# Expert MLP on one core: biases folded into the weights and the residual, token rows stored as fp16 parts, a longer run per partition at the end

## The diff under test

- A token's row is written as two fp16 parts (scaled by 32), 128 words for both. The row's channel 0 is replaced by the constant 1. A normalised row sums to zero, so row 0 of each w1 is subtracted from all its rows by a product with a constant matrix on TensorE (fp32), and b1 takes the place of row 0, written by one small transfer per expert. w1 is loaded whole into the arena that the attention has left, and is split by ScalarE (high) and VectorE (low) out of PSUM.
- The gates form a matrix (tokens x experts), are turned to experts x tokens, multiplied by b2, and added into `x2` before the tiles.
- The bias products leave both layers of the tile loop, and GpSimd and ScalarE split only w2 (eight pieces, not sixteen).
- In the tile loop the transposes are two fp16 products; one ScalarE copy takes both parts; gelu stays on ScalarE; the high part of h moves to VectorE; the weighing of the low result part moves to ScalarE. Rows have 12 buffers, not 6, and the gate and id are read from the row's buffer without a copy.
- At the end partition p holds four neighbouring tokens, so a run in DRAM has 2 KB and not 512 B; the output goes out in four stores and not eight.

```diff
@@ -74,8 +75,7 @@
...
     tri = p[:, None] < p[None, :]
-    sel = S * ((p % E)[:, None] == np.arange(E)[None, :]) * (p < 3 * E)[:, None]
-    return np.concatenate([tri, np.ones((P, P)), np.repeat(sel, P, axis=1)], 1).astype(np.float16)
+    return np.concatenate([tri, np.ones((P, P)), np.eye(P)], 1).astype(np.float16)
@@ -89,12 +89,12 @@
...
     put("ones", 1.0)
+    put("less0", S * (np.eye(P) - (p == 0)[:, None]))
     put("hm", head[:, None] == head[None, :])
...
     put("jt", np.arange(TAB)[None, :])
-    put("part", (p // E)[:, None] == np.arange(3)[None, :])
     put("pad", (K * NTOK + np.arange(2 * E)[None, :] * P + p[:, None]).astype(np.uint32).view(np.float32))
@@ -148,10 +148,15 @@
...
         bf = sb("bf", F + C)
-        bs = sb("bs", F + C, F16)
-        bpart = [sb(f"bpart{i}", F + C, F16) for i in range(3)]
-        csh = sb("csh", (2 + E) * P, F16)
-        trih, onesh, selh = csh[:, 0:P], csh[:, P:2 * P], csh[:, 2 * P:(2 + E) * P]
+        bhl = sb("bhl", 2 * F, F16)
+        csh = sb("csh", 3 * P, F16)
+        trih, onesh, identh = (csh[:, i * P:(i + 1) * P] for i in range(3))
+        xsb = sb("xs", XS * ROW)
+        xs = [xsb[:, i * ROW:(i + 1) * ROW] for i in range(XS)]
+        xsh = xsb[:].bitcast(F16)
+        xsh = [xsh[:, i * 2 * ROW:i * 2 * ROW + 2 * P] for i in range(XS)]
+        m01a = sb("m01", K * NT * E)
+        m01f = m01a[:].rearrange("p (r t e) -> p r t e", r=K, e=E)
         st = sb("st", NT * 6)
@@ -173,14 +178,19 @@
...
         ar_ln.again()
+        w1s = [ar_ln(F) for _ in range(E)]
+        ar_ln.again()
         w1t = [ar_ln(2 * F, F16) for _ in range(U)]
-        xsh, xsl = [ar_ln(P, F16) for _ in range(XB)], [ar_ln(P, F16) for _ in range(XB)]
+        xT = [ar_ln(2 * P, F16) for _ in range(XB)]
+        ypart = [ar_ln(C) for _ in range(2)]
...
         otv = ot.rearrange("p (s t c) -> p s t c", s=2, t=NT)
+        ar_qf.again()
+        gT = ar_qf(NTOK)
         ar_qf.again()
@@ -331,20 +343,21 @@
...
             sp.dma_start(csh[:], csh_d).then_inc(s_csh, 16)
-            for k in range(3):
-                sp.dma_start(bf[k * E:(k + 1) * E, 0:F], b1_d).then_inc(s_bias, 16)
-                sp.dma_start(bf[k * E:(k + 1) * E, F:F + C], b2_d).then_inc(s_bias, 16)
+            sp.dma_start(bf[0:E, 0:F], b1_d).then_inc(s_bias, 16)
+            sp.dma_start(bf[0:E, F:F + C], b2_d).then_inc(s_bias, 16)
...
             for n in range(WPIECES):
-                src = w1_d if n < WPIECES // 2 else w2_d
-                at = n % (WPIECES // 2) * WST
                 if n >= 2:
                     sp.wait_ge(s_wl, n - 1)
-                sp.dma_start(wst[n % 2][:], src[:, at:at + WST]).then_inc(s_wst[n % 2], 16)
+                sp.dma_start(wst[n % 2][:], w2_d[:, n * WST:(n + 1) * WST]).then_inc(s_wst[n % 2], 16)
+            sp.wait_ge(s_q1, CH)
+            for i in range(E // 2):
+                sp.dma_start(ar_ln.t[:, 2 * i * F:2 * (i + 1) * F], w1_d[:, 2 * i * F:2 * (i + 1) * F]).then_inc(s_w1s[i], 16)
@@ -366,8 +379,13 @@
...
             load_tables(0)
-            sp.wait_ge(s_wl, WPIECES // 2)
-            sp.wait_ge(s_q1, CH)
+            for e in range(E):
+                sp.wait_ge(s_w1h, e + 1)
+                sp.wait_ge(s_w1l, e + 1)
+                if e == 0:
+                    sp.wait_ge(s_sel, 1)
+                sp.dma_start(w1p[0:1, e * 2 * F:(e + 1) * 2 * F], bhl[e:e + 1, :]).then_inc(s_w1b, 16)
+            sp.wait_ge(s_w1b, 16 * E)
             for u in range(XB):
@@ -380,9 +398,9 @@
...
-                sp.wait_ge(s_fT, t - U + 1)
-                sp.wait_ge(s_meta, t - U + 1)
-                sp.dma_start(xs[u], rows_d[bass.ds(row, P), :]).then_inc(s_xl[u], 16)
+                if t >= XS:
+                    sp.wait_ge(s_ysc[u], 16 * (t // U - 1))
+                sp.dma_start(xs[t % XS], rows_d[bass.ds(row, P), :]).then_inc(s_xl[t % XS], 16)
                 sp.wait_ge(s_L1, t - U + 1)
@@ -392,10 +410,10 @@
...
             load_results(sp, 0)
-            for c in range(PC):
-                sp.wait_ge(s_res, c + 1)
-                sp.dma_start(out_d[:, c * PN:(c + 1) * PN], outb[:, c * PN:(c + 1) * PN]).then_inc(s_out, 16)
-            sp.wait_ge(s_out, 16 * PC)
+            for c in range(CH):
+                sp.wait_ge(s_res, (c + 1) * PC // CH)
+                sp.dma_start(out_d[:, c * CN:(c + 1) * CN], outb[:, c * CN:(c + 1) * CN]).then_inc(s_out, 16)
+            sp.wait_ge(s_out, 16 * CH)
@@ -419,13 +436,9 @@
...
                 pool.wait_ge(s_wh, n + 1)
-                if n < WPIECES // 2:
-                    hi, lo = (w1v[:, n, i] for i in range(2))
-                    src = wst[n % 2][:]
-                else:
-                    k0 = (n - WPIECES // 2) * (WST // C)
-                    hi, lo = (w2v[:, k0:k0 + WST // C, i] for i in range(2))
-                    src = wst[n % 2][:].rearrange("p (k h) -> p k h", h=C)
+                k0 = n * (WST // C)
+                hi, lo = (w2v[:, k0:k0 + WST // C, i] for i in range(2))
+                src = wst[n % 2][:].rearrange("p (k h) -> p k h", h=C)
                 nc.gpsimd.tensor_tensor(lo, src, hi, ALU.subtract).then_inc(s_wl, 1)
@@ -436,13 +449,11 @@
...
             toeplitz(3)
+            toeplitz(4)
             for n in (4, 5):
                 w_lo(n)
-            toeplitz(4)
+            toeplitz(5)
             for n in (6, 7):
-                w_lo(n)
-            toeplitz(5)
-            for n in range(8, WPIECES):
                 w_lo(n)
@@ -450,30 +461,17 @@
...
                 for r, t in [(r, t) for r in range(K) for t in range(c * CT, (c + 1) * CT)]:
-                    pool.wait_ge(s_row1 if r else s_row0, c + 1 if r else t + 1)
+                    if t % CT == 0:
+                        pool.wait_ge(s_row1 if r else s_row0, c + 1)
                     pool.indirect_dma_start(rows_d, bass.IndirectOffsetOnAxis(ap=posu[:, r * NT + t:r * NT + t + 1], axis=0),
...
-            def keep_meta(t, u, loads):
-                pool.wait_ge(s_xl[u], 16 * loads)
-                nc.gpsimd.tensor_copy(meta[u].bitcast(U32), xs[u][:, C:ROW].bitcast(U32)).then_inc(s_meta, 1)
             def back(t, u):
                 pool.wait_ge(s_y, t + 1)
-                pool.indirect_dma_start(back_d, bass.IndirectOffsetOnAxis(ap=meta[u][:, 1:2].bitcast(U32), axis=0),
+                pool.indirect_dma_start(back_d, bass.IndirectOffsetOnAxis(ap=xs[t % XS][:, C + 1:C + 2].bitcast(U32), axis=0),
                                         yy[u], None).then_inc(s_ysc[u], 16)
-            for t in range(3):
-                keep_meta(t, t, 1)
             def step(t, u, k, at):
-                if exists(at, 3):
-                    w, loads = (u + 3) % U, k + (u + 3) // U + 1
-                    if exists(at, 3 - U):
-                        pool.wait_ge(s_ysc[w], 16 * (loads - 1))
-                    keep_meta(t + 3, w, loads)
                 back(t, u)
@@ -536,11 +534,8 @@
...
                 act.wait_ge(s_wsc, n + 1)
-                if n < WPIECES // 2:
-                    copy(w1v[:, n, 0], wst[n % 2][:]).then_inc(s_wh, 1)
-                else:
-                    k0 = (n - WPIECES // 2) * (WST // C)
-                    copy(w2v[:, k0:k0 + WST // C, 0], wst[n % 2][:].rearrange("p (k h) -> p k h", h=C)).then_inc(s_wh, 1)
+                k0 = n * (WST // C)
+                copy(w2v[:, k0:k0 + WST // C, 0], wst[n % 2][:].rearrange("p (k h) -> p k h", h=C)).then_inc(s_wh, 1)
@@ -567,16 +562,14 @@
...
             nc.scalar.dma_start(xch, x_ch).then_inc(s_xch, 16)
+            kv1_out(0)
             for n in range(4, 6):
-                w_hi(n)
-            kv1_out(0)
-            for n in range(6, 10):
                 w_hi(n)
...
             nc.scalar.activation(xch, xch, ACT.Identity, bias=bns[:, 1:2]).then_inc(s_xcb, 1)
-            for n in range(10, WPIECES - 2):
+            for n in range(6, 8):
                 w_hi(n)
@@ -598,21 +591,23 @@
...
                 ins.then_inc(s_ge, 1)
+                if c >= 2:
+                    act.wait_ge(s_row0, c - 1)
                 for t in range(c * CT, (c + 1) * CT):
-                    nc.scalar.activation(rr[0][:, t, 0:C], ps[6 + c % 2][:, t % CT * C:(t % CT + 1) * C], ACT.Identity,
-                                         bias=smv[:, 3, t:t + 1], scale=smv[:, 4, t:t + 1]).then_inc(s_row0, 1)
-                act.wait_ge(s_row0, (c + 1) * CT)
-                t = slice(c * CT, (c + 1) * CT)
-                copy(rr[1][:, t, 0:C], rr[0][:, t, 0:C]).then_inc(s_row1, 1)
+                    a = slice(t % CT * C, (t % CT + 1) * C)
+                    ins = nc.scalar.activation(hg[c % 2][:, a], ps[6 + c % 2][:, a], ACT.Identity, bias=smv[:, 3, t:t + 1], scale=smv[:, 4, t:t + 1])
+                ins.then_inc(s_xr, 1)
+                act.wait_ge(s_xr, c + 1)
+                if c == 0:
+                    act.wait_ge(s_start, 1)
```

(228 more changed lines are left out.)

12 lines of the change are left out of this document (5 added, 7 removed).

## The computation

```python
x = x + conv(_ln_c(x))          # qkv 1x1, depthwise 5x5, grouped 1x1, linear attention, projection, batch norm
t = _to_tokens(x)               # 2048 tokens of 128 channels
n = _ln_t(t)
logits = n @ W_g
probs = softmax(logits)
top_w, top_idx = top_k(probs, 2)
h = einsum('bsh,ehf->bsef', n, w1) + b1      # w1: 8 x 128 x 512
h = gelu(h)
expert_out = einsum('bsef,efh->bseh', h, w2) + b2
out = einsum('bskh,bsk->bsh', take(expert_out, top_idx), top_w)
x = _from_tokens(t + out)
```

## Baseline

| | before |
|---|---|
| median of three runs | 266.82 us (266.0 to 267.12) |
| profiled execution, its own time | 265.96 us |
| its span | 263.8 us |
| mean granted TensorE clock | 0.889 |
| busy: TensorE / VectorE / ScalarE / GpSimd | 191.4 / 166.5 / 128.2 / 163.7 us |
| granted clock 140 to 167 us, 167 to 175 us, 175 to 238 us | 0.50, 0.75, 1.00 |

### Its profile

One profiled execution on the slowest core, in us unless ns is written; L12 is line 12 of the kernel. 1 busy time (PEld: TensorE's weight loads), 2 busy tenths in 40 slices (PEclk: granted clock), 3 DMA queues, 4 the chain that ended last, 5 costly groups with the idle time before them and its releaser, 6 DMA issues.

```text
span 263.8 us, 5723 instructions
## 1 busy us (share of the span) xinstructions
PE 191.4 (73%) x1860; PEld 166.8 (63%) x1860; DVE 166.5 (63%) x540; ACT 128.2 (49%) x254; POOL 163.7 (62%) x198
## 2 busy tenths in 40 slices
PE   0389999999989896988741000698899999996051
PEld 0335979998989796755430000588799889995020
DVE  3879775371375744979879910177878878888042
ACT  2464084315303652739886000586688777873000
POOL 3069999599999642304777775137656656666250
PEclk9999999999999999798985555599999999999655
DMA  5900032260211225000111351545657676641392
GB/s 167 364 7 0 2 93 88 80 242 1 80 40 42 76 86 151 0 2 20 52 62 52 97 194 51 181 138 204 211 173 241 219 249 199 227 140 42 114 288 96
DMA packets 25532, 31.46 MB, mean 119 GB/s; under 512 B 3584, under 2 KB 16152, under 8 KB 25376
## 3 DMA queue, kind: packets, MB, share of 16 engines
q1 hardware_dynamic: 20832, 24.31, 28.1%
q0 software_dynamic: 2272, 4.69, 5.4%
q10 hardware_dynamic: 2400, 2.10, 2.7%
HBM read 14.13 MB, written 6.73 MB: 79 GB/s over the span
## 4 chain that ended last, share of the span: by engine, by line
POOL 26%; SPq 18%; PE 15%; DMA 13%; DVE 12%; issue 10%; ACT 3%; ACTq 1%; POOLq 0%
POOL ar_t L316 18%; PE ps L1053 7%; SPq L387 6%; SPq L362 6%; POOL expert_rows L454 5%; DMA ar_t<-expert_rows 5%; SPq L385 4%; DMA ar_qf<-rank_rows 3%; DMA bandf<-in_band 3%; PE ps L1006 2%; POOL w1p L429 2%; PE ps L1080 1%; DVE ar_ln L745 1%; DVE st L867 1%; DMA wst<-in_w 1%
## 5 line engine op out<-in xcount | busy, mean ns | idle before, releaser
L316 POOL TENSOR_TENSOR ar_t<-bandf,pwt 128x640 f32<-128x640 f32 (+1 forms) x56 | 60.4, 1114 | 12.4 <-DVE ar_ln L711 12.4
L465 POOL DMA_INDIRECT rank_rows<-ar_t x39 | 38.4, 985 | 30.0 <-DVE ar_t L979 28.9
L1053 PEld LDWEIGHTS ps<-ar_x,ar_t 128*128 128x128 f32 x480 | 54.4, 191 | 3.0 <-POOL ar_t L316 1.6
L1053 PE MATMUL ps<-ar_x,ar_t 128*128 128x128 f32 (+2 forms) x480 | 55.3, 274 | 1.2 <-POOL ar_t L316 1.2
L454 POOL DMA_INDIRECT expert_rows<-ar_t,rt x32 | 32.1, 1003 | 19.0 <-ACT ar_t L602 10.4
L1006 PE MATMUL ps<-ar_ln 128*128 128x128 f16 x468 | 40.2, 223 | 0.0
L959 DVE SCALAR_TENSOR_TENSOR ar_t<-ar_t 128x512 f16<-128x512 f32 x39 | 27.1, 695 | 14.6 <-ACT ar_t L490 12.2
L1006 PEld LDWEIGHTS ps<-ar_ln 128*128 128x128 f16 x468 | 35.2, 100 | 0.5
L1247 PE MATMUL ps<-w2p,ar_t 128*128 x156 | 34.2, 273 | 1.4 <-DVE ar_t L979 1.4
L1006 PE MATMUL ps<-csh,bs 128*128 x156 | 34.7, 223 | 0.0
L1216 PE MATMUL ps<-cst,ar_t 128*128 128x128 f32 x39 | 11.9, 305 | 28.9 <-DMA ar_t<-expert_rows 28.9
(11 more groups left out here) (142 smaller groups left out, 381.5 us busy)
## 6 DMA issues: line engine op xcount, KB each, us to landing
ar_ln<-w1p SPq DMA_DIRECT2D x39, 256.0 KB
wst<-in_w SPq DMA_DIRECT2D x16, 256.0 KB, 2.9
ar_t<-expert_rows SPq DMA_DIRECT2D x39, 65.0 KB
bandf<-in_band SPq DMA_DIRECT2D x3, 640.0 KB, 7.1
ar_ln<-in_x_tok SPq DMA_DIRECT2D x4, 256.0 KB, 4.3
ar_u<-in_x_ch ACTq DMA_DIRECT2D x1, 1024.0 KB, 4.7
ar_qf<-rank_rows SPq DMA_DIRECT2D x4, 256.0 KB, 5.6
ar_qf<-rank_rows ACTq DMA_DIRECT2D x4, 256.0 KB, 6.1
```

The costliest lines, as they stand in the source:

```text
L316: ins = engine.tensor_tensor(out[:, o, g0:g1], band, w.unsqueeze(2).unsqueeze(3).broadcast_to(shape), ALU.mult)
L465: pool.indirect_dma_start(back_d, bass.IndirectOffsetOnAxis(ap=meta[u][:, 1:2].bitcast(U32), axis=0), yy[u], None).then_inc(s_ysc[u], 16)
L1053: ins = mm_(out[:, :, y0:y1], th[h % 2][:, at:at + P], xpv[ty][:, :, g, y0 + dy:y1 + dy], start=dy == 2, stop=dy == 1)
```

## Expected

It counted three stages: the head up to the row scatters, 39 expert tiles with TensorE full at 1.72 us each, and the end. Terms -1 -1 -6 -2 = -10 gave 257 us from 266.8, range 250 to 264.

## On the chip

The edit cost 2.7% of the run time.

The changed kernel took 273.97 us (median, 271.82 to 274.84), the kernel before 266.56 us on the same chip. The ratio is 1.0269, 95% interval 1.0209 to 1.0328: the change made the kernel 2.7% slower. The profiled execution has a span of 270.0 us against 263.8 us.

The account below looks back on a forecast made before the run.

Parts of the forecast that it names:

- the head: Up to the scatter of token rows: GpSimd and ScalarE splits saved against +3.5 us of new waits, net about -1 us.
- The preparation of w1, b1 and b2 fits under the scatters: Between head and tiles: eight products, splits, row writes and gates times b2 should fit under 41 us of scatters.
- TensorE starts the tiles less cold: At the start of the expert tiles: TensorE begins them less cold, -1 us.
- The tiles run at 1.55 us instead of 1.72: The 39 expert tiles: bias products leave full TensorE, VectorE gains work, SyncE still issues two loads per tile; -6 us.
- The end gives 2 us: At the end: result loads, 7.92 us in the chain, get 2 KB runs, -2 us.
- a way to a slower kernel, 269 us: Preparation outlasts the scatters by 6 us and VectorE keeps tiles at 1.72 us: about 269 us; slower given 0.07.

## Looking back

### Why the prediction was wrong

The forecast was 257 us, 10 us faster; the kernel took 273.97 us against 266.56 us.

**The main cause was not in the sum: a store that SyncE issued too late.** The step that failed is the head, up to the first scatter of token rows: it was forecast 1 us shorter and came out 10.8 us longer (132.3 against 121.5 us), of which the late store explains some 9 us. The new load of w1, which waits for q1 (until the attention has left that memory) and moves 2 MB, was put ahead of the store of the padding rows in SyncE's program. The store of those rows, out of a buffer in SBUF, left at 109.1 us instead of 101.6 us, though its data lay ready at 94.8 us, and landed only after 9.4 us, behind the 2 MB. VectorE, which wants to overwrite that buffer in the middle of the attention's division, stood still for 9.0 us, and the first row scatter came at 132.3 us and not at 121.5 us. With the store moved ahead of the w1 load, and nothing else changed, the kernel took 264.22 us, 9.75 us less (9.3 us by the ratios to the kernel before beside each). With only the w1 load put ahead of the store in the kernel before, it took 275.82 us, 10.0 us more than the 265.81 us beside it. With the store after the wait for q1 but ahead of the loads it took 267.77 us: about 3.5 us are the wait for q1, about 6 us the four loads, whose issue takes SyncE 1.8 us and whose bytes make the store land in 9.4 and not 5.3 us. The prediction priced instructions on TensorE, VectorE, ScalarE and GpSimd, and never asked what stands behind a new transfer in the issuing engine's order.

The Trainium skill, "DMA: Bandwidth & Descriptors", section "Queues, rings and completion order", says that each DMA engine takes the descriptors of one ring in order. The traces agree as to time: the same store landed in 4.3 us with nothing ahead, in 5.3 us with the four loads of 512 KB behind it, and in 9.4 us with them ahead.

**Even so the expected 10 us would not have come: with the store in place it is 1.6 us by the medians beside each other (264.22 against 265.81), 0.3 to 1.3% by the interval.** The steps, one by one, by traces of the kernel before and of the kernel with the store first, unless the changed kernel is named:

- *The head gives 4.6 us (splits taken off GpSimd and ScalarE) and takes 3.5 us, net -1.* Net it was +1.5 us: the first row scatter at 123.0 us against 121.5 us. The costs were about as forecast: the split of b1 into fp16 parts takes VectorE 1.4 us in front of the attention's division, as the prediction feared, and the way from the first projection to the first scatter is 1.8 us longer (12.1 against 10.3 us). The savings were mis-sized, about 1.8 us in place of 4.6. GpSimd's two splits brought VectorE's turning of q1 forward by only 1.3 us (102.50 against 103.76 us), as with them gone the chain is TensorE's own work from 63.9 us on, but for two copies by ScalarE. ScalarE's splits brought its next copy forward by only 0.6 us (110.00 against 110.61 us), as it then waited 2.9 us for TensorE, and TensorE for VectorE's division.
- *The preparation of w1, b1 and b2 fits under the scatters.* It nearly did. The eight row stores of b1, issued one by one by SyncE, ended with a landing at 166.7 us and three weight loads followed, so the first row load came 6.3 us after the last row scatter's issue, before 2.9 us: 3.4 us lost, none forecast.
- *TensorE starts the tiles less cold, -1 us.* It did not. Over the 10 us from the first row load on, the granted clock was 0.70 in the kernel before, 0.66 with the store first and 0.63 in the changed kernel. There TensorE had been busy for 7.1 of the 8 us up to 175 us, at 0.93, but then waited 5.3 us for the first rows, and from 175 to 185 us the clock was 0.51 (the 1.2 GHz level); the first 24 products of the tiles took 2.77 us, 0.115 us each, against 0.056 us each later. Around the late store the clock fell as well: TensorE was busy 7.0 of 15 us from 105 to 120 us (13.2 in the kernel before), and from 120 to 130 us the clock was 0.50, where the kernel before had 0.83. What that cost was not measured by itself.
- *The tiles run at 1.55 us instead of 1.72, -6 us.* The engines were better than that: 1.42 to 1.44 us per tile where nothing was missing (TensorE busy 7.0 of 7 us from 199 to 206 us of the changed kernel, VectorE 6.4). The stage still gave only 4.4 us (75.4 against 79.8), 4.8 in the changed kernel. The missing term is SyncE: two loads per tile at 1.26 us together, and two table reads of 0.72 to 1.86 us each per six tiles, make 1.71 us per tile in one group and 1.76 us over five, and TensorE waited 7.2 us for row loads. The prediction named SyncE's two loads and did not add the table reads. It also took 1.72 us, the distance of one pair of neighbouring tiles, for the pace before; over the whole loop that was 1.81 us, with SyncE's stream at 1.82. With the store first and six of the table reads left out the kernel took 256.63 us, 7.6 us less than with the store first alone; the same omission gave 4.1 us in the kernel before.
- *The end gives 2 us.* The result loads' link in the chain fell from 7.92 to 6.30 us in the changed kernel, 1.6 us; the last additions, now with a stride, took 1.14 us a pair where they had taken 0.75, and the stage gave 1.3 us there. With the old end put back the kernel was 2.1 us slower by the medians, 1.2 us in the trace. This step held, about.

The prediction also named a way to a slower kernel, 269 us: a preparation that outlasts the scatters, and a VectorE that holds the tiles at 1.72 us. It pointed at the same w1 preparation, but at another effect of it: VectorE did not hold the tiles at 1.72 us, and the 3.4 us lost behind the scatters are less than the 9.75 us of the store.

For the table reads, the Trainium skill, "DMA: Bandwidth & Descriptors", section "Latency and other measured facts", gives a floor of about 600 ns for `tensor_load`. The traces agree: no table read of the changed kernel took less than 0.72 us, and half of its expert reads 0.97 us or more.

### What to carry to other kernels

When a change adds a transfer, list what the issuing engine does after it, in program order: each later transfer is held by the new one's wait and may land later behind its bytes, and a buffer's release may hang on it. A load that waits for a late event belongs behind all that could already go. And when a loop's busiest engine is relieved, add up the issuing engine's own stream per round, the register reads included: here it was 1.76 us against TensorE's 1.44. It could be read ahead of the change, as SyncE's three lines of the loop stood with 6, 6 and 4% in the chain of the kernel before. And take a loop's pace from its first to its last round: one pair gave 1.72 us where the mean was 1.81.

### What the runs showed of the hardware

- Reading six table entries into SyncE's registers took 0.72 to 1.86 us per read in the changed kernel, and six such reads fewer made the whole kernel 7.6 us faster with the store first, and 4.1 us in the kernel before.
- A store of 455 KB landed in 4.3 us with nothing ahead of it, in 5.3 us with four loads of 512 KB behind it, and in 9.4 to 9.5 us with these loads ahead of it in the same queue.
- After TensorE had waited 5.3 us for the first rows of the tiles, its granted clock was 0.51 from 175 to 185 us, and a product took 0.115 us in place of 0.056.
